# Quantising the third FFN weight on VectorE alone, and moving GpSimd's skips and bias, in a hybrid block kernel

## What was changed

VectorE quantises all four quarters of the third FFN weight, after the first FFN's `hidden` steps; the first batch's up and gate products are issued without input maps between them; GpSimd's skip is split in scaling and adding, with the adding behind `s_rec`; the bias is added earlier; `rotate_back(1)`, `output_map(1)`, the filler products (`stay_busy`), and `project(0, 1)` take other places.

```diff
@@ sync
             def first_stacks():
-                sp.wait_ge(s_down_q, 2)
+                sp.wait_ge(s_quant[2], NE // 2)
@@ gpsimd
-            def skip(q, apart=False):
-
+            def skip_scale(q):
                 for t in range(TT):
                     pool.wait_ge(s_h[0], q * TT + t + 1)
                     g.tensor_tensor(xd[:, t], h[0][:, t], d_b[:, :], ALU.mult).then_inc(s_dh, 1)
-                if apart:
-                    pool.wait_ge(s_rec, q * 2 + 2)
+
+            def skip_add(q):
                 for t in range(TT):
                     pool.wait_ge(s_dh, q * TT + t + 1)
                     g.tensor_tensor(xd[:, t], xd[:, t], xin[:, t], ALU.add).then_inc(s_xd, 1)
+
+            def skip(q, apart=False):
+
+                skip_scale(q)
+                if apart:
+                    pool.wait_ge(s_rec, q * 2 + 2)
+                skip_add(q)
...
-            def quantise_down(u):
-                pool.wait_ge(s_half, 1)
-                pool.wait_ge(s_sgn[2], u + 1)
-                at = slice(2 * u, 2 * u + 2)
-                mag, sgn_w = (t.rearrange("p (k e) -> p k e", e=D)[:, at] for t in (absw[2], signs[2]))
-                g.tensor_scalar(mag, mag, whalf[:, 2:3], None, ALU.is_gt).then_inc(s_over, 1)
-                pool.wait_ge(s_over, u - 1)
-                g.tensor_tensor(wd_q[:, at], mag, sgn_w, ALU.mult).then_inc(s_down_q, 1)
...
             def first_trip():
+                hidden_low(0, 0, 0)
                 norm_rstd(0, 1)
-                for u in (2, 3):
-                    quantise_down(u)
-                    hidden_low(0, 0, u - 2)
-                hidden_low(0, 0, 2)
-                hidden_low(0, 0, 3)
-                skip(1)
+                for u in range(1, NE // 2):
+                    hidden_low(0, 0, u)
+                skip_scale(1)
+                pool.wait_ge(s_rec, 3)
+                skip_add(1)
                 norm_rstd(2, 0)
                 norm_rstd(1, 1)
+
+                pool.wait_ge(s_first, 8)
+                add_bias(0, first=True)
                 hidden_low(0, 1, 0)
                 norm_rstd(0, 2)
+                skip_scale(2)
 
             def second_trip():
                 for u in range(1, NE // 2):
                     hidden_low(0, 1, u)
-                add_bias(0, first=True)
-                skip(2)
+                pool.wait_ge(s_rec, 6)
+                skip_add(2)
@@ scalar, first_trip
                 high(0, 0, 0)
-                copy_hT(0, 1)
                 tanh(0, 0, 2)
                 high(0, 0, 1)
                 tanh(0, 0, 3)
                 high(0, 0, 2)
+                copy_hT(0, 1)
                 high(0, 0, 3)
...
                 copy_hT(2, 0)
                 biased(0, 0)
+                biased(0, 1)
                 copy_hT(1, 1)
-                biased(0, 1)
@@ vector
             def first_trip():
+                hidden(0, 0, (0, 1))
                 dve.wait_ge(s_x, 32)
                 moments(0, 1, xin)
-                hidden(0, 0, (0,))
-                quantise(2, (0,))
-                hidden(0, 0, (1,))
+                hidden(0, 0, (2, 3, 4, 5))
                 normalise(0, 1, xin)
-                hidden(0, 0, (2,))
-                quantise(2, (1,))
-                hidden(0, 0, (3, 4, 5, 6, 7))
-                recurrence(1)
+                hidden(0, 0, (6, 7))
+                quantise(2, range(NE // 2))
+                states(1)
                 link(v.tensor_scalar(k_down[:, 0:1], wscale[:, 0:1], wscale[:, 1:2], 2.0, ALU.mult, ALU.mult))
                 link(v.tensor_scalar(k_down[:, 1:2], k_down[:, 0:1], wscale[:, 2:3], None, ALU.mult))
                 ffn_residual(0, 0, x1, x2)
                 dve.wait_ge(s_res[0], 1)
                 moments(2, 0, x2)
+                rotate_back(1)
+                normalise(2, 0, x2)
                 residual1(1)
-                normalise(2, 0, x2)
@@ tensor
             def down(f, q, t, fresh=False):
                 for e in range(NE):
-                    if fresh and e < NE // 2:
+                    if fresh:
                         pe.wait_ge(s_quant[2], e // 2 + 1)
-                    elif fresh:
-                        pe.wait_ge(s_down_q, e // 2 - 1)
@@ tensor, first_trip
-                up_gate(0, 0, range(0, 4), fresh=True)
+                up_gate(0, 0, range(NE), fresh=True)
                 transpose_norm(0, 1)
-                up_gate(0, 0, (4, 5), fresh=True)
+                stay_busy(3)
                 input_maps(1)
-                up_gate(0, 0, (6, 7), fresh=True)
                 down(0, 0, 0, fresh=True)
                 down(0, 0, 1)
+                stay_busy(11)
                 output_map(1)
-                stay_busy(11)
                 transpose_norm(2, 0)
                 stay_busy(3)
...
                 project(0, 0)
+                project(0, 1)
                 transpose_norm(1, 1)
-                project(0, 1)
```

More of the change, by code:

```diff
@@ L170, in hybrid_block_kernel @@
         s_ones = sem("max_row_ones_ready")
-        s_down_q = sem("last_down_quarters_quantised")
         s_first = sem("first_batch_part_steps")
-        s_half = sem("last_threshold_ready")
-        s_over = sem("down_quarters_over_half")
         s_gam = sem("gamma_ready")
@@ L980, in _ @@
             link(v.tensor_scalar(wscale[:, 2:3], att_ps[:, 2, 0:1], 1.0 / (D * FE), Q_EPS, ALU.mult, ALU.add))
-            v.tensor_scalar(whalf[:, 2:3], wscale[:, 2:3], 0.5, None, ALU.mult).then_inc(s_half, 1)
-            dve.wait_ge(s_half, 1)
+            link(v.tensor_scalar(whalf[:, 2:3], wscale[:, 2:3], 0.5, None, ALU.mult))
             def first_trip():
+                hidden(0, 0, (0, 1))
                 dve.wait_ge(s_x, 32)
                 moments(0, 1, xin)
-                hidden(0, 0, (0,))
-                quantise(2, (0,))
-                hidden(0, 0, (1,))
+                hidden(0, 0, (2, 3, 4, 5))
                 normalise(0, 1, xin)
-                hidden(0, 0, (2,))
-                quantise(2, (1,))
-                hidden(0, 0, (3, 4, 5, 6, 7))
-                recurrence(1)
+                hidden(0, 0, (6, 7))
+                quantise(2, range(NE // 2))
+                states(1)
                 link(v.tensor_scalar(k_down[:, 0:1], wscale[:, 0:1], wscale[:, 1:2], 2.0, ALU.mult, ALU.mult))
```

## The program it belongs to

```python
def ternary_quant(w):
    scale = jnp.mean(jnp.abs(w)) + EPS
    q = jnp.clip(jnp.round(w / scale), -1.0, 1.0) * scale
    return w + jax.lax.stop_gradient(q - w)

def ffn(x, W_up, W_gate, W_down):
    wu, wg, wd = ternary_quant(W_up), ternary_quant(W_gate), ternary_quant(W_down)
    hidden = silu(x @ wu.T) * (x @ wg.T)
    return hidden @ wd.T

def recurrence(x):                          # A, gB, C complex, 32 states
    new_re = A_re * h_re - A_im * h_im + bu_re   # over the 256 tokens
    new_im = A_re * h_im + A_im * h_re + bu_im
    return H_re @ C_re.T - H_im @ C_im.T + D * x

x = x + recurrence(layernorm(x))
x = x + ffn(layernorm(x))
x = x + attention(layernorm(x))
x = x + ffn(layernorm(x))
```

## Baseline

| | |
|---|---|
| Median of three runs | 431.41 us (429.24 to 431.59) |
| Profiled execution | 428.47 us, span 426.8 us |
| TensorE busy | 383.9 us (90%) |
| VectorE busy | 351.2 us (82%) |
| ScalarE busy | 174.9 us (41%) |
| GpSimd busy | 202.0 us (47%) |

### Profiler output for the unedited kernel

How to read it: one execution, slowest core, us unless ns; L and a number is a source line. 1 busy time by engine, 2 the same in 40 slices (tenths; PEclk the granted TensorE clock), 3 DMA queues, 4 the chain that set the end, 5 groups by cost and what they waited for, 6 DMA issues and landing times.

```text
span 426.8 us, 8797 instructions
## 1 busy us (share of the span) xinstructions
PE 383.9 (90%) x3202; PEld 287.2 (67%) x3202; DVE 351.2 (82%) x683; ACT 174.9 (41%) x290; POOL 202.0 (47%) x260
## 2 busy tenths in 40 slices
PE   6976987698999999999999999999999988979887
PEld 2445665465877788768876787778777766566475
DVE  7896698958987988898988898899888865887765
ACT  3963132153317431662239132833274315603513
POOL 5238317128415763395427651775256422902713
PEclk9998999989999999999999999999999999998999
DMA  6900093039004510092008400560037000820000
GB/s 210 307 2 0 28 115 36 25 53 123 2 0 66 88 51 2 23 122 55 0 2 112 60 25 0 76 75 25 2 54 98 27 2 13 124 41 2 2 27 25
DMA packets 23092, 22.39 MB, mean 52 GB/s; under 512 B 2964, under 2 KB 22548, under 8 KB 23060
## 3 DMA queue, kind: packets, MB, share of 16 engines
q1 hardware_dynamic: 23062, 21.99, 29.5%
HBM read 7.08 MB, written 2.10 MB: 22 GB/s over the span
## 4 chain that ended last, share of the span: by engine, by line
PE 46%; DVE 27%; POOL 11%; issue 7%; ACT 4%; DMA 2%; SPq 2%; DVEq 0%; POOLq 0%; ACTq 0%
PE ffn_ps L1209 13%; PE ffn_side L1223 9%; PE att_ps L1233 5%; DVE nmax L844 3%; POOL pexp L435 3%; POOL hid_lo L408 3%; DVE stats L730 3%; PE att_side L1325 3%; PE att_ps L1240 3%; DVE h L741 3%; POOL rstd L392 2%; ACT pexp L575 2%; PE att_side L1312 2%; DVE up L789 2%; DVE hid L794 2%
## 5 line engine op out<-in xcount | busy, mean ns | idle before, releaser
L408 POOL TENSOR_TENSOR hid_lo<-hid,hid_hi 128x512 f16<-128x512 f32 x63 | 74.0, 1180 | 71.9 <-ACT hid_hi L548 61.0
L543 ACT ACTIVATE th<-ffn_ps,k_tanh 128x512 f32<-128x512 f32 x64 | 44.4, 693 | 83.8 <-PE ffn_ps L1209 61.2
L435 POOL TENSOR_SCALAR_AFFINE_SELECT pexp<-pexp 128x512 f32<-128x512 f32 x64 | 53.3, 858 | 25.3 <-ACT pexp L575 25.3
L789 DVE SCALAR_TENSOR_TENSOR up<-th,ffn_ps 128x512 f32<-128x512 f32 x64 | 43.3, 677 | 22.2 <-ACT th L543 17.7
L1223 PE MATMUL ffn_side<-wd_q,hid_hi 128*128 128x256 f16 x240 | 55.3, 277 | 5.5 <-POOL hid_lo L408 5.4
L1223 PE MATMUL ffn_side<-wd_q,hid_lo 128*128 128x256 f16 x240 | 55.3, 276 | 0.0
L389 POOL TENSOR_SCALAR vs<-mv 128x2 f32<-128x2 f32 x32 | 6.5, 202 | 100.9 <-DVE mv L735 99.1
L575 ACT ACTIVATE pexp<-att_ps 128x1024 f32<-128x1024 f32 x64 | 48.9, 826 | 5.1 <-PE att_ps L1289 5.1
L548 ACT CAST hid_hi<-hid 128x512 f16<-128x512 f32 x60 | 37.5, 625 | 30.1 <-DVE hid L794 24.3
L794 DVE SCALAR_TENSOR_TENSOR hid<-up,ffn_ps 128x512 f32<-128x512 f32 x64 | 43.7, 683 | 6.4 <-PE ffn_ps L1209 2.6
L844 DVE TENSOR_REDUCE nmax<-att_ps 128x4 f32<-128x1024 f32 x32 | 38.8, 1213 | 0.6 <-PE att_ps L1257 0.5
(11 more groups left out here) (206 smaller groups left out, 870.4 us busy)
## 6 DMA issues: line engine op xcount, KB each, us to landing
w_f<-parts SPq DMA_DIRECT2D x48, 128.0 KB, 4.7
q_even<-parts SPq DMA_DIRECT2D x24, 128.0 KB, 4.0
k_even<-parts SPq DMA_DIRECT2D x24, 128.0 KB, 5.3
xin<-in_x SPq DMA_DIRECT2D x8, 256.0 KB, 2.8
out<-x SPq DMA_DIRECT2D x7, 256.0 KB, 2.2
w_f<-in_w_up SPq DMA_DIRECT2D x1, 1024.0 KB, 7.5
w_f<-in_w_gate SPq DMA_DIRECT2D x1, 1024.0 KB, 9.7
w_f<-in_w_down SPq DMA_DIRECT2D x1, 1024.0 KB, 12.2
```

Of the source, the lines that this page charges most:

```text
L408: g.tensor_tensor(hid_lo[:, 2 * u:2 * u + 2], hid[:, u % 2], hid_hi[:, 2 * u:2 * u + 2], ALU.subtract).then_inc(s_hlo[f], 1)
L435: g.affine_select(out=blocks, in_=blocks, compare_op=ALU.is_ge, fill=0.0, base=0, pattern=[[0, HG], [1, P]], channel_multiplier=-1).then_i ...
L543: a.activation(th[:, u % 2], ffn_ps[2 * u % 3][:, :], ACT.Tanh, scale=k_tanh[:, 0:1]).then_inc(s_th[f], 1)
L789: v.scalar_tensor_tensor(up1[:, u % 2], th[:, u % 2], 1.0, ffn_ps[k % 3][:, :], ALU.add, ALU.mult).then_inc(s_up1[f], 1)
```

## Expected

It took VectorE's relay, with waits over GpSimd's quantising, to bound the stretch before the loop, and TensorE the loop. Gains of 2.7 and about 1 us made 3.7, discounted to 3.4: 428.0 us, range 425.4 to 430.8.

## Measured

The edit saved 1.3% of the run time.

| | before | after |
|---|---|---|
| Median of the first comparison | 430.33 us (4 runs, 426.71 to 431.59) | 423.31 us (4 runs, 422.05 to 424.58) |
| Ratio, 95% interval | | 0.9872 (0.9833 to 0.9911) |
| Median of a second comparison, with more runs | 428.69 us (19 runs) | 423.71 us (8 runs) |
| Ratio, 95% interval | | 0.9893 (0.9852 to 0.9935) |
| Profiled execution | 428.47 us, span 426.8 us | 422.05 us, span 420.3 us |

The kernel became faster, by 1.1 to 1.3%. Ratios and their intervals leave out executions more than 1.5% above the fastest of their kernel; medians, counts and ranges include them. VectorE is busy as long as before; what changed is what it waits for and what runs beside it.

What follows compares the result with a forecast made beforehand.

Steps and rivals of the forecast that it cites:

- GpSimd's quantising holds the start back: Before the loop: waits run over GpSimd's quantising; with VectorE doing it, hidden steps end near 34.6, quarters 38, states 41 us.
- GpSimd beside VectorE slows the recurrence: Recurrence: add, scan and rotations are slow beside GpSimd's low parts and skips, costing 2.06 us in batch 1, as much in batch 2.
- perhaps 1 us in each: Recurrences of batches 1 and 2: moving skips and bias away saves about this, as low part and scaling still overlap the add.
- Hiding the rotations behind the norm: First FFN: rotate_back moved behind the residual is hidden behind the norm's trip over GpSimd; no separate size given.
- the output map now ahead of the transposition gives back about 0.6: After the first FFN's residual: of its 3.3 us, about 0.6 is lost, so the second batch starts 2.7 us earlier.
- the discount behind the sum: Whole kernel: the summed gain of 3.7 us was discounted to 3.4, giving 428 us.
- batch 2's term: Batch 2's recurrence before the loop: gives about 1 us more.
- the residual's term: Before the loop: the first FFN's residual comes some 3.3 us earlier.
- a rival in which the new order would cause the loss between the input maps and the last quarters: TensorE, idle there, gets its lower clock during the projections; with delayed low parts, some 3 us each, 434 us; slower 0.09.

## Afterwards

### Why the prediction was wrong

The prediction gave 428.0 us (425.4 to 430.8) from a starting point of 431.41, a gain of 3.4 us. Measured were 423.31 us and a gain of 7.0 in the first comparison; with more runs 423.71 us and a gain of 5.0 by the medians, 4.6 by the ratio. The direction and the main mechanism were right; the starting point and the size were not. The starting point is the larger part of the miss, and the 7.0 us of the first comparison owe 2 us or more to the draw of a few executions.

**Main cause of the gain.** Work left the path in two places before the loop. Up to the first FFN's residual 3.4 us are won (44.58 to 41.19), in the recurrence of batch 2 another 1.15 to 1.2, in sum 4.5; the fastest executions of the two kernels, 426.50 and 422.05 us, are 4.45 apart. The first part needs both halves of the change, the quantising on VectorE and the moved skips, bias and rotations. With GpSimd's half of the quantising put back and the rest of the change kept, the residual starts at 44.05 us, and the kernel took 428.45 us, no less than before (ratio 1.0013, 0.9977 to 1.0049). With the quantising change alone it starts at 42.81, and the kernel took 426.78 us, 1.5 us less than before by the ratio. With only the rotations put back ahead of the residual it starts at 42.79.

**GpSimd's quantising holds the start back.** The prediction said that the chain ran over GpSimd's quarters and that VectorE alone would end `hid` near 34.6, the quarters near 38 and the states near 41 us. The trace after has 34.7, 38.7 and 40.7. What it did not name is the second limit behind it: with the quarters put back on GpSimd, VectorE stood idle 1.25 us for TensorE, whose down products came after 2.96 us without work and took 5.12 us, with a granted clock of 0.61 and 0.54 in 38 to 42 us and 1.00 in the next two. In the kernel before, TensorE was as late, and the slowed add, scan and rotations hid this wait. Changing the order lets the products run between the quarters at full clock.

**GpSimd beside VectorE slows the recurrence.** The prediction put 2.06 us of slowing in each of two batches and saved "perhaps 1 us in each", as it expected the add to stay slow in both. Measured: in batch 1 the add and scan went from 1.25 and 1.11 us to 0.42 and 0.68, 1.25 us, since GpSimd's skip scaling was over 0.34 us before the add began; in batch 2 the scan and rotations gave 1.14 us, and the add stayed at 1.24 because a low part still runs beside it. With only batch 0's bias and batch 2's skip put back, scan and rotations were 1.10, 0.77 and 0.85 us again, and everything behind them came 1.2 us later in the trace. The Trainium skill, SBUF — State Buffer, section Who interferes with whom, says that a VectorE instruction with two SBUF inputs contends with a GpSimd instruction that reads SBUF; these traces agree, with 0.42 against 1.24 us for the add. The two rotated products ahead of the add read PSUM and one SBUF tensor, and took 0.47 and 0.48 us in batch 1 of the kernel after although GpSimd's scaling ran beside them until 39.25 us.

**Hiding the rotations behind the norm.** Right: with only the rotations put back ahead of the first FFN's residual, it starts 1.6 us later (42.79 instead of 41.19), in part because GpSimd's adding of the skip then runs beside them and one of them takes 0.85 us instead of 0.42.

**The first failed step: "the output map now ahead of the transposition gives back about 0.6".** It gave back at most 0.07 us. The first half of the norm that the transposition needs is ready at 44.8 us in the trace after, and the output map ends its 1.13 us from 43.87 just then. The start of batch 2's recurrence kept 3.32 of the 3.39 us. This term cost the prediction 0.5 us, the discount behind the sum another 0.3, for which it named no mechanism, the low estimate of batch 2's term 0.2, and the residual's term 0.1: in sum 1.1, the difference of 4.5 and 3.4.

**The second failed step, and the larger: the starting point and the clock.** The prediction subtracted from the median of three runs, 431.41 us. Over 19 and 31 runs the kernel before has medians of 428.69 and 427.72: 2.7 to 3.7 us of the miss of 4.7 is this, bad luck of three runs taken as the level of the kernel. What moves the time is at least in part TensorE's clock. The six of those 50 executions with a mean granted clock of 1.00 took 426.72 to 427.12 us, and all those at 0.980 or less took 429.65 us or more; at 0.988 the times spread from 426.80 to 429.87, so the mean does not tell all. In the first two traces 1.43 of the 6.43 us between the kernels come from TensorE at 0.66 of its clock at 86 to 91 us before and at 1.00 after; in a second trace of the changed kernel it was at 0.66 too and the 1.43 us were gone. Another 0.5 us lies between 100 us and the end. Most of it is the stretch between the last two attention residuals, 27.38 us before and 26.94 after; there the kernel before has the clock at 0.57 (384 to 388 us) and the other trace does not. The second trace of the changed kernel, with the clock down to 0.50 in 380 to 382 us, took 27.36. The prediction had the clock only as a way to become slower, by a rival in which the new order would cause the loss between the input maps and the last quarters; there the granted clock is 1.00 in both traces of the kernel after. The Trainium skill, TensorE: Matmul & The Clock Gate, section Part 1: The HAM clock gate, says that the clock has two levels, 1.2 and 2.4 GHz, and that the moment at which it rises differs between runs of one kernel. The levels agree with these traces, whose windows of 2 us reach 0.50 and 1.00. The run-to-run difference that they show is one of falling: 1.00 and 0.66 in the same 5 us of the changed kernel.

**Still open.** Whether the changed order makes the loss rarer. Of twelve executions of the changed kernel one had a mean granted clock of 0.988 or less. It was one of ten with batch 0's bias and batch 2's skip put back, two of ten with the quantising change alone, seven of ten with the quantising put back and eight of ten with the rotations put back; of the kernel before it was 17 of 31 and 12 of 19. The kernel before has a low stretch at 40 us in its trace that costs no time, so its mean does not compare directly. With twelve filler products in the kernel before, which has that stretch too, it was two of ten, and the clock behind the wait was 1.00 in the trace; yet the time stayed at 428.5 us. So the order may well bear on how often the clock falls, but no run here shows how, nor why the time did not follow the fillers.

### What to carry to other kernels

When two engines share a preparation and a third waits for it, undo each half alone before believing a sum: at the first FFN's residual one half here was worth 0.5 us alone, the other 1.8, both together 3.4. Place VectorE's work with two SBUF inputs where GpSimd is idle, and hold back those operations of GpSimd whose results are needed late until VectorE has done such work (here with a semaphore of the recurrence). Before pricing a change of 1% on a kernel whose runs spread over 1%, take the starting point from many runs and look at the granted clock behind each of TensorE's waits.

### What the runs showed of the hardware that was not expected

The slowing is not a fixed price of overlap but depends on how far GpSimd's instruction has got: the same 64x256 add took 0.42 us alone, 0.62 when GpSimd's skip_add was 0.4 us old at its start, and 1.24 when a 1.15 us low part was 0.2 us old. In the last case the add ended 0.28 us after the low part, which fits a VectorE that is held until GpSimd is nearly done; these few pairs do not prove it. It acts on GpSimd too: its two skip scalings took 2.30 us beside VectorE's quarters, and 1.52 in batch 2, while the four quarters took 4.03 us, against 0.74 for one that ran with GpSimd idle. And one program, with the same wait of 1.86 us, kept TensorE's full clock in one execution and lost it in another, at a price of 1.43 us.
